# Experts' first layer with units in partitions and tokens in columns, and sixteen tiles' expert numbers loaded at once

**Profile.** How to read it: one execution, slowest core, us unless ns; L and a number is a source line. 1 busy time by engine, 2 the same in 40 slices (tenths; PEclk the granted TensorE clock), 3 DMA queues, 4 the chain that set the end, 5 groups by cost and what they waited for, 6 DMA issues and landing times.

```text
span 725.7 us, 20770 instructions
## 1 busy us (share of the span) xinstructions
PE 618.1 (85%) x5405; PEld 460.6 (63%) x5410; DVE 488.2 (67%) x2334; ACT 327.1 (45%) x1250; POOL 263.7 (36%) x589
## 2 busy tenths in 40 slices
PE   1899999999999999966999999999927787878943
PEld 1666666666666667644777777777726675657832
DVE  4678888888888887887444444444412389999886
ACT  0333333333333333322444444444402488888884
POOL 4145555555555554561000000000046666665121
PEclk9999999999999999986999999999965558787565
DMA  5910011111111111011111111111111112111000
GB/s 178 359 30 22 29 31 31 31 31 31 31 31 31 31 31 31 23 42 56 53 51 51 51 50 51 51 54 51 45 43 51 48 44 60 51 58 51 29 16 29
DMA packets 43392, 37.45 MB, mean 52 GB/s; under 512 B 7942, under 2 KB 39910, under 8 KB 42982
## 3 DMA queue, kind: packets, MB, share of 16 engines
q1 hardware_dynamic: 38400, 28.37, 12.7%
q0 software_dynamic: 4096, 8.40, 3.7%
q10 hardware_dynamic: 870, 0.40, 0.2%
HBM read 22.90 MB, written 12.06 MB: 48 GB/s over the span
## 4 chain that ended last, share of the span: by engine, by line
PE 58%; DVE 16%; issue 9%; POOL 6%; ACT 6%; DMA 2%; SPq 1%; DVEq 1%; ACTq 0%; POOLq 0%
PE bank L657 19%; PE bank L866 10%; PE bank L876 7%; PE bank L851 4%; PE bank L869 3%; POOL we_sb L590 3%; PE bank L669 2%; PE bank L645 2%; PE bank L950 2%; DVE s_act L1315 2%; ACT g_c L1021 2%; DVE g_e_p L1269 2%; PE bank L917 1%; DVE g_rh_p L1252 1%; DVE xt_sb L1577 1%
## 5 line engine op out<-in xcount | busy, mean ns | idle before, releaser
L590 POOL DMA_INDIRECT we_sb<-slots_out,slot x64 | 66.2, 1034 | 229.3 <-DMA slots_out<-e_y 204.0
L657 PE MATMUL bank<-bias,ones_b 128*128 128x256 bf16 (+1 forms) x434 | 104.3, 248 | 0.0
L866 PE MATMUL bank<-we_sb,xg_t 128*128 x450 | 99.2, 330 | 0.0
L1079 ACT ACTIVATE e_at<-bank 128x384 f32<-128x384 f32 x75 | 36.9, 491 | 103.6 <-PE bank L851 103.6
L572 POOL DMA_INDIRECT slots_in<-h_tok,sent x64 | 73.5, 1148 | 17.6 <-issue 17.1
L950 PEld LDWEIGHTS bank<-r_t,rwh_sb 128*128 128x128 f32 x254 | 58.7, 272 | 29.8 <-ACT r_t L1165 24.7
L950 PE MATMUL bank<-r_t,rwh_sb 128*128 128x32 f32 x254 | 61.9, 333 | 13.3 <-ACT r_t L1165 12.7
L1021 ACT ACTIVATE g_c<-bank 128x32 f32<-128x32 f32 x128 | 25.3, 198 | 100.9 <-PE bank L657 100.9
L540 POOL TENSOR_SCALAR hot_q<-iota_e,tix 128x12 f32<-128x12 f32 x64 | 20.8, 330 | 127.4 <-DVE tix L1308 127.4
L657 PEld LDWEIGHTS bank<-g_rh_p,w_prod 128*128 128x128 f16 x384 | 27.7, 98 | 58.6 <-DVE g_rh_p L1252 24.2
L1436 DVE TENSOR_TENSOR xg_t<-bank,xg_t 128x128 f16<-128x128 f32 x75 | 21.9, 291 | 62.7 <-ACT xg_t L1071 62.7
(11 more groups left out here) (212 smaller groups left out, 1614.6 us busy)
## 6 DMA issues: line engine op xcount, KB each, us to landing
xg<-slots_in SPq DMA_DIRECT2D x75, 64.0 KB, 1.7
slots_out<-e_y SPq DMA_DIRECT2D x75, 64.0 KB, 1.6
e_gl<-in_we SPq DMA_DIRECT2D x32, 144.0 KB, 2.2
we_sb<-in_we SPq DMA_DIRECT2D x1, 2304.0 KB, 19.6
res<-in_x_tok SPq DMA_DIRECT2D x1, 2048.0 KB, 13.0
res<-x SPq DMA_DIRECT2D x16, 128.0 KB, 2.0
out<-o_sb SPq DMA_DIRECT2D x32, 64.0 KB, 1.6
xt_sb<-in_x_t SPq DMA_DIRECT2D x1, 1792.0 KB, 8.3
```

What stands on the lines that cost most here:

```text
L590: pool.indirect_dma_start(out=y_got[:, k, 2 * m + p, :], out_offset=None, in_=slots_out, in_offset=bass.IndirectOffsetOnAxis(ap=slot[:, k, ...
L657: return pe.matmul(dst, w, v, start=False, stop=False, skip_group_check=True)
L866: pe.matmul(ps[p][:, 0:HR], xg_t[p][:, x_part, :], we1_p[:, ds(e * (2 * HR) + (at + w_part * W_LO), HR)], start=(x_part == 0 and w_part == ...
L1079: act.activation(e_at[p][:, :], et_ps[:, 0:HR], ACT.Copy).then_inc(e_at_ready, 1)
```

**Old kernel.**

| what | value |
| --- | --- |
| time, median of 3 runs | 728.78 us (726.75 to 729.26) |
| profiled execution, its own time | 727.56 us |
| its span | 725.7 us |
| TensorE busy in the span | 618.1 us (85%) |
| TensorE busy, 440 to 460 us | 19.60 of 20.00 us, granted clock 1.00 |
| VectorE, ScalarE busy, 440 to 460 us | 8.82 and 9.07 us |
| GELU, 128x384 without a bias (L1086) | 491 ns |
| GELU, 128x128 with a column bias, shared layer (L1049) | 364 ns |
| multiply, 128x384 (L1448) | 557 ns |
| multiply with a column bias, 128x128, shared layer (L1315) | 342 ns |
| first-layer products L866 | x450, 99.2 us |
| first-layer bias products L869 | x150, 49.5 us |

**Task.**

```python
logits = (xf @ Wr + br) / TAU
top_val, top_idx = jax.lax.top_k(logits, 2)
top_w = jax.nn.softmax(top_val, axis=-1)
...
h = jnp.einsum('nd,edh->enh', xf, We1) + be1[:, None, :]
a, g = jnp.split(h, 2, axis=-1)
act = a * jax.nn.gelu(g, approximate=False)
yE = jnp.einsum('enh,ehd->end', act, We2) + be2[:, None, :]
yr = jnp.einsum('end,ne->nd', yE, w)
```

**Modification.** The first layer's operands change places: the expert's weights become the stationary operand, in pieces of 128 units, and the turned tokens the moving one, so that the result has units in partitions. The activations are then used as they are by the second layer, without being turned back, and the first layer's bias is added per partition by ScalarE and VectorE from a table `be1_col` that is computed once. The second layer moves to the head of TensorE's step. Its expert numbers are read for sixteen tiles at a time, eighteen registers with the two tiles before.

```diff
-N_TABLE = N_SLOT_TILES + -N_SLOT_TILES % 4
+T_BLOCK = 16
+N_TABLE = N_SLOT_TILES + -N_SLOT_TILES % T_BLOCK
...
+            pe.matmul(tile_ps[0:E, 0:N_TABLE], ones_f[0:1, 0:E], eid_m[:, :], start=True, stop=True).then_inc(eid_spread, 1)
+            pe.wait_ge(tile_hot_ready, 1)
+            for c in range(E_ROWS):
+                mm = pe.matmul(tile_ps[:, c * N_TABLE:(c + 1) * N_TABLE], be1_sb[:, c * P:(c + 1) * P], tile_hot[:, :],
+                               start=(c == 0), stop=(c == E_ROWS - 1), skip_group_check=True)
+            mm.then_inc(be1_done, 1)
...
-            def expert(i, p, n):
-
+            def expert(i, j):
+                p = j % 2
                 if valid(i - 2, 0, N_SLOT_TILES):
-                    pe.wait_ge(e_act_ready, i - 1)
+                    e = expert_of(j - 2)
+                    pe.wait_ge(e_act_ready, 3 * (i - 1))
+                    if valid(i - 4, 0, N_SLOT_TILES):
+                        pe.wait_ge(e_y_ready, i - 3)
                     for c in range(3):
-                        mm = pe.transpose(et_ps[:, c * P:(c + 1) * P], e_act[p][:, c * P:(c + 1) * P], ident[:, :])
-                        if c == 0 and valid(i - 4, 0, N_SLOT_TILES):
-                            pe.wait_ge(e_y_ready, i - 3)
-                        if c == 1 and valid(i, 0, N_SLOT_TILES):
-                            pe.wait_ge(xg_t_ready, i + 1)
-                    mm.then_inc(eT_done, 1)
-                elif valid(i, 0, N_SLOT_TILES):
+                        pe.matmul(ey_ps[p][:, 0:D], e_act[p][:, c * P:(c + 1) * P],
+                                  we2_sb[:, ds(e * HR + c * D, D)], start=(c == 0), stop=False)
+                    pe.matmul(ey_ps[p][:, 0:D], scale_row[:, :], bias3[:, ds(e * D + B2_AT, D)], start=False,
+                              stop=True).then_inc(ey_done, 1)
+                if valid(i, 0, N_SLOT_TILES):
                     pe.wait_ge(xg_t_ready, i + 1)
                 if valid(i + 1, 0, N_SLOT_TILES):
                     turn_in(i + 1, 1 - p)
                 if valid(i, 0, N_SLOT_TILES):
-                    e = expert_of(n, p)
+
+                    e = expert_of(j)
                     for half, ps in enumerate((eg_ps, ea_ps)):
                         at = (1 - half) * HR
-                        for x_part, w_part in ((0, 0), (1, 0), (0, 1)):
-                            pe.matmul(ps[p][:, 0:HR], xg_t[p][:, x_part, :],
-                                      we1_p[:, ds(e * (2 * HR) + (at + w_part * W_LO), HR)],
-                                      start=(x_part == 0 and w_part == 0), stop=False)
-                        mm = pe.matmul(ps[p][:, 0:HR], scale_row[:, :], bias3[:, ds(e * (2 * HR) + (B1_AT + at), HR)],
-                                       start=False, stop=True)
+                        for c in range(3):
+                            for x_part, w_part in ((0, 0), (1, 0), (0, 1)):
+                                mm = pe.matmul(ps[p][:, c * P:(c + 1) * P],
+                                               we1_p[:, ds(e * (2 * HR) + (at + c * P + w_part * W_LO), P)],
+                                               xg_t[p][:, x_part, :], start=(c == 0 and x_part == 0 and w_part == 0),
+                                               stop=(c == 2 and w_part == 1), skip_group_check=True)
                         mm.then_inc(up_done, 1)
...
-            with pe.Fori(1, N_TABLE // 4 - 1) as k:
-                four_experts(4 * k)
-            four_experts(N_TABLE - 4)
-            four_experts(N_TABLE)
-
+            with pe.Fori(1, N_TABLE // T_BLOCK - 1) as k:
+                pe.load(e_regs, eid[0:1, ds(k * T_BLOCK - 2, T_BLOCK + 2)])
+                for j in range(T_BLOCK):
+                    expert(k * T_BLOCK + j, j)
+            last = N_TABLE - T_BLOCK
+            pe.load(e_regs, eid[0:1, last - 2:N_TABLE])
+            for j in range(N_SLOT_TILES + 2 - last):
+                expert(last + j, j)
...
-                    act.activation(e_at[p][:, :], et_ps[:, 0:HR], ACT.Copy).then_inc(e_at_ready, 1)
...
-                    act.activation(e_gl[p][:, :], eg_ps[p][:, 0:HR], ACT.Gelu,
-                                   scale=1.0 / W_SCALE).then_inc(e_gelu, 1)
+                    for c in range(3):
+                        act.activation(e_gl[p][:, c * P:(c + 1) * P], eg_ps[p][:, c * P:(c + 1) * P], ACT.Gelu,
+                                       scale=1.0 / W_SCALE, bias=be1_col[:, 3 + c, ds(i, 1)]).then_inc(e_gelu, 1)
...
+            dve.wait_ge(eid_spread, 1)
+            dve.tensor_scalar(tile_hot[:, :], tile_ps[0:E, 0:N_TABLE], iota_p[:, 0:1], None, ALU.is_equal)\
+               .then_inc(tile_hot_ready, 1)
...
-                    dve.wait_ge(e_gelu, i + 1)
                     dve.wait_ge(up_done, 2 * i + 2)
                     if valid(i - 2, 0, N_SLOT_TILES):
-                        dve.wait_ge(eT_done, i - 1)
-                    dve.scalar_tensor_tensor(e_act[p][:, :], ea_ps[p][:, 0:HR], 1.0 / W_SCALE, e_gl[p][:, :], ALU.mult,
-                                             ALU.mult).then_inc(e_act_ready, 1)
+                        dve.wait_ge(ey_done, i - 1)
+                    for c in range(3):
+                        dve.wait_ge(e_gelu, 3 * i + c + 1)
+                        dve.scalar_tensor_tensor(e_act[p][:, c * P:(c + 1) * P], ea_ps[p][:, c * P:(c + 1) * P],
+                                                 be1_col[:, c, ds(i, 1)], e_gl[p][:, c * P:(c + 1) * P], ALU.add,
+                                                 ALU.mult).then_inc(e_act_ready, 1)
```

More of the change, by code:

```diff
@@ L43 @@
 N_SLOT_TILES = 2 * TOKENS // P + E - 1
-N_TABLE = N_SLOT_TILES + -N_SLOT_TILES % 4
+T_BLOCK = 16
+N_TABLE = N_SLOT_TILES + -N_SLOT_TILES % T_BLOCK
 REGION = TOKENS + P
 N_ROWS = E * REGION + P
-B1_AT, B2_AT = 0, E * 2 * HR
+E_ROWS = 2 * HR // P
+FIRST_ROWS = E * E_ROWS
+B2_AT = 0
 BS1_AT = B2_AT + E * D
@@ L53 @@
 N_BIAS = BG_AT + 3 * P
-BIAS_ROWS = N_BIAS // P
+KEPT_ROWS = N_BIAS // P
+BIAS_ROWS = FIRST_ROWS + KEPT_ROWS
 BX_AT, RB_AT, BP_AT = N_BIAS, N_BIAS + P, N_BIAS + 2 * P
-ROWS = BIAS_ROWS + 3
+ROWS = KEPT_ROWS + 3
 W_SCALE = 64.0
@@ L205, in build @@
         e_act = [sb(f"e_act{p}", [P, HR]) for p in range(2)]
-        e_at = [sb(f"e_at{p}", [P, HR]) for p in range(2)]
+        be1_sb = sb("be1_sb", [E, 2 * HR])
+        iota_p = sb("iota_p", [E, 1])
+        tile_hot = sb("tile_hot", [E, N_TABLE])
+        be1_col = sb("be1_col", [P, E_ROWS, N_TABLE])
         e_y = [sb(f"e_y{p}", [P, D]) for p in range(2)]
@@ L318, in build @@
         e_act_ready = sem("e_act_ready")
-        eT_done = sem("eT_done")
-        e_at_ready = sem("e_at_ready")
+        eid_spread = sem("eid_spread")
+        tile_hot_ready = sem("tile_hot_ready")
+        be1_done = sem("be1_done")
+        be1_ready = sem("be1_ready")
         ey_done = sem("ey_done")
@@ L373, in build @@
         ea_ps, eg_ps = bank[0:2], bank[2:4]
-        ex_ps, et_ps, ey_ps = bank[4], bank[5], bank[6:8]
+        ex_ps, tile_ps, ey_ps = bank[4], bank[5], bank[6:8]
         rank_at, count_at, wsum_at, spare_at = 0, 2 * E, 3 * E, 2 * P
@@ L404, in _ @@
             sp.dma_start(xt_sb[:, 0:first], x_t[:, 0:first]).then_inc(gru_in, 16)
-            sp.dma_start(bias_in[0:BIAS_ROWS, :], bias).then_inc(bias_loaded, 16)
+            sp.dma_start(bias_in[0:KEPT_ROWS, :], bias[FIRST_ROWS:BIAS_ROWS, :]).then_inc(bias_loaded, 16)
             sp.dma_start(wp_sb[:, :], gru_wp).then_inc(gru_in, 16)
@@ L411, in _ @@
             sp.dma_start(head_w[:, P:P + E], wr).then_inc(ffn_in, 16)
-            sp.dma_start(br_row[:, :], bias[BR_AT // P:BR_AT // P + 1, 0:E].to_broadcast([P, E])).then_inc(ffn_in, 16)
+            sp.dma_start(br_row[:, :], bias[FIRST_ROWS + BR_AT // P:FIRST_ROWS + BR_AT // P + 1, 0:E]
+                         .to_broadcast([P, E])).then_inc(ffn_in, 16)
             for c in range(4):
-                sp.dma_start(bs1_col[:, c:c + 1], bias[BS1_AT // P + c:BS1_AT // P + c + 1, :].rearrange("r n -> n r"))\
-                  .then_inc(ffn_in, 16)
+                row = FIRST_ROWS + BS1_AT // P + c
+                sp.dma_start(bs1_col[:, c:c + 1], bias[row:row + 1, :].rearrange("r n -> n r")).then_inc(ffn_in, 16)
             sp.wait_ge(bias_split, 3)
@@ L433, in _ @@
             sp.dma_start(we2_sb[:, :], we2).then_inc(exp_in, 16)
+            sp.dma_start(be1_sb[:, :], bias[0:FIRST_ROWS, :].rearrange("(e c) n -> e (c n)", c=E_ROWS)).then_inc(exp_in, 16)
             for dst, src in ((wx_sb, rnn_wx), (rwh_sb, rnn_wh), (w1_raw, w1_t), (w2_raw, w2_t)):
@@ L525, in _ @@
             pool.memset(acc[:, :], 0.0).then_inc(acc_ready, 1)
+            pool.iota(iota_p[:, :], [[0, 1]], base=0, channel_multiplier=1,
+                      allow_small_or_imprecise_dtypes=True).then_inc(consts, 1)
             pool.memset(minus_half[:, :], -0.5).then_inc(consts, 1)
@@ L598, in _ @@
             pool.wait_ge(l1_in, 16 * 10)
-            pool.wait_ge(consts, 14)
+            pool.wait_ge(consts, 15)
```

(45 more changed lines are left out.)

**After the run.** Run time went up by 2.5%.

The changed kernel takes 746.15 us (median of 4 runs, 745.88 to 747.78), the kernel before 728.71 us in the runs beside it: ratio 1.0254, 95% interval 1.0232 to 1.0275. It is slower by 17 us by the medians. The profiled execution has a span of 744.3 us, against 725.7 us before.

A forecast was written before the change was run, and what follows sets the result against it. TensorE sets the pace before; after the change SyncE comes close, at 2.08 us a tile. The stage falls from 194 to 156 us, 38 saved, and the bias table adds 1: 728.8 - 38 + 1 = 692 us, 80% between 679 and 714.

The forecast's parts named there:

- The array's work on a tile: Expert stage, TensorE: 2.47 us less 0.32 for bias products and 0.34 for turns, plus 0.07 for eighteen products: 1.88 us.
- The weight loads: First layer on TensorE: loads should hide behind 128 columns; with 0.005 us lost on each, eighteen products take about 1.05 us.
- ScalarE and VectorE stay below the tile: Expert stage: ScalarE needs 1.35 us a tile and VectorE 1.6, both below TensorE's 1.88 us.
- SyncE's cadence of stores and loads: Expert stage: store to next load plus the load takes 1.9 to 2.2 us a tile; 2.08 us taken.
- The loop turns three times in place of seventeen: TensorE's loop in the expert stage: fewer turns, worth about 6 us over the stage.
- The addresses computed from a register: Rival, TensorE's sequencer: 0.1 us and more for each of eighteen pieces, 2.75 us a tile, 741 us; slower had chance 0.09.
- The bias table ahead of the stage: Computing the table before the expert stage costs about 1 us.

**Why the prediction was wrong.**

The main cause of the slowdown is the register work of TensorE's sequencer, the part that reads instructions, loads registers and computes addresses. The loads of eighteen registers, 4.4 us each, stop TensorE four times; with these loads left out the changed kernel took 724.9 us in place of 746.15, so they cost 21 us. The twelve address computations of a tile then hold the tile at 2.50 us; with fixed addresses in their place the kernel took 693.9 us (one run), so they cost another 31 us. Together they eat the gain and 17 us more.

Point by point:

- **The array's work on a tile falls from 2.47 to 1.88 us.** Right for the array, which was no longer what set the pace. With fixed addresses the shortest tiles took 1.90 us and the eighteen products 1.00 us (forecast 1.05). The weight loads did hide behind 128 columns.
- **ScalarE and VectorE stay below the tile.** Right: busy 9.43 and 10.85 of 20 us between 440 and 460 us.
- **SyncE's cadence of stores and loads makes it 2.08 us, 692 us in all.** This limit was never reached by the change, but it was sized well: with the addresses fixed and no loads the kernel took 693.9 us, 2.07 us a tile over four tiles, and its chain ran through store, row number and load.
- **"The loop turns three times in place of seventeen, worth about 6 us over the stage."** This step failed. It counted the loop turns that go and nothing for the load of eighteen registers that comes with each block. Such a load lasts 4.4 us and, with the loop's turn, takes 4.96 us out of the stage (7.45 us from one second layer to the next in place of 2.49). Behind it the granted clock is at 1.2 GHz, and the next tile takes 3.67 us. The old layout with the sixteen-tile loads took 744.2 us against 727.7, with four gaps of about 4 us and a lower granted clock behind each (0.79, 0.57, 0.57 and 0.72 on average from 374 to 382, 422 to 430, 469.8 to 472 and 514 to 520 us), so this half of the change loses 16.5 us alone.
- **The addresses computed from a register were left to the other side, as an unlikely case of 0.1 us and more for each of eighteen, at 741 us.** That was the second failed step. The mechanism was the right one and was given a small chance; its size was near by count (twelve computations, not eighteen, since products with one piece of weights share its address) and by price: the sequencer starts one of its own instructions every 0.124 us, twenty to a tile, 2.48 us, and the tile took 2.50, not 2.75. Leaving out three additions took 18 to 20 us off the kernel. That 741 us lies close to the 746.15 measured is partly luck: this cause alone gives 724.9 us, and the loads, which that case did not hold, add the rest. The prediction had judged the sequencer by a kernel in which it was hidden: before, TensorE was busy 19.60 of 20 us, which shows that instructions were there in time and not what they cost. The same trace held the sequencer's own 1.8 us for a tile with no load in it, 0.7 us under the array's 2.47.
- **The bias table ahead of the stage costs about 1 us.** Mis-sized: the first tile's products began at 334.13 us before and at 335.96 after, 1.8 us later: VectorE works on the table until 332.58 us and on other small pieces until 334.69 before it turns to the first tile.

The two halves of the change also do not add up. Once the sequencer sets the pace, loads are hidden nowhere: the new layout with the old loads of two registers took 753.1 us, more than the whole change, because each such load put nearly 0.7 us into its tile and each turn of the loop 0.39. Before the change the array was the slower part, and a load and a turn together showed as 0.46 us in every fourth tile. In the new layout the big load is thus the better one: sixteen tiles with one load of eighteen take 45.4 us (465.02 to 510.41), with loads of two 46.7 us (sixteen times the 2.92 us of four tiles from 441.39 to 453.07), and with no load 40.2.

The Trainium skill (Advanced Engine Details and Errata, Sequencer Loop) says that control instructions are executed by the sequencer in its own code while other engine instructions can be read and queued. The traces agree for the kernel before, whose array hides loads of two registers, and show where it ends: at a load of eighteen TensorE stood idle for 4.06 us with the old layout and for 5.07 us with the new.

What stays open: no kernel was run that loads sixteen registers, or smaller groups, inside the stage, that computes fewer addresses with right results, or that puts more cheap instructions of another kind in. Why a load of eighteen registers took 4.4 us and the one of sixteen ahead of the stage 1.31 is not known. With all loads ahead of the stage, sixteen and then two took 1.30 and 0.55 us, together less than half of the one of eighteen; whether they would inside the stage was not tried.

**What to carry to other kernels.**

A saturated engine says nothing of how much its sequencer has left. Before cutting one matmul into three with register addresses, count the sequencer's own instructions for one tile, at 0.124 us each as measured here, and add the register loads (0.54 us for two, 4.4 us for eighteen). Compare that sum with the array's new time, not with its old one. The trace of the kernel before has both the counts and the durations. Products that share a piece of weights can share one address, and a long load of registers shows in full where few instructions stand ready ahead of the array.

**What the runs showed of the hardware.**

- A load of registers lasted 0.54 us for two, 1.30 to 1.31 us for sixteen (once in each of six kernels, always ahead of the stage) and 4.4 us for eighteen. Where nothing hid it, a load of two took nearly 0.7 us of TensorE's time and one of eighteen 4.6 to 4.7 us, 5.0 to 5.1 with a turn of the loop.
- TensorE's sequencer started one of its own instructions every 0.124 us, although each lasted 0.03 to 0.07 us: twenty made a tile of 2.48 us and seventeen one of 2.10, with as many products in both.
- With fixed addresses, float16 products of 128 columns with a weight load each came every 0.056 us at full clock.
- The second layer's three float32 products took 0.93 us with the sequencer as the limit and 0.72 us with instructions in store, although nothing in them had changed: the second layer's own address computations stand there too.
- In the stage 11 instruction packets of 16 KB were read, before 2, and nine of them by 422 us, the end of the loop's first pass; one fell between 440 and 530 us, with two loads of registers in that stretch. The gap at 465 us was as long as the others, and without the loads it was gone, so the reading of instructions is not what makes it. From 388.05 to 419.38 us the tile took 2.61 us, from 437.71 to 465.02 us 2.48; whether the packets cost that 0.13 us was not tried. The Trainium skill (Advanced Engine Details and Errata, ISA Cache) gives TensorE 128 KB in lines of 16 KB; the packets' size agrees.
